# GpSimd's order in the token loop: the first norm's root before the seventh scatter of rows instead of before the eighth

## The diff under test

The first norm's root moves one scatter forward in GpSimd's order: six scatters, the root, two scatters, where it was seven, the root, one. No instruction is added or removed.

```diff
                 if s:
                     row_tails(it)
-                    send(it, 0, 2 * KT - 1)
+                    send(it, 0, 2 * KT - 2)
                 if b:
                     power(it, 0)
                 if s:
-                    send(it, 2 * KT - 1, 2 * KT)
+                    send(it, 2 * KT - 2, 2 * KT)
```

## The computation

```python
# layer 0, x of (4, 256, 64, 64)
x = x + conv_attention(group_norm(x))        # 3x3 neighbourhood, softmax over 9 keys
# layer 1, tokens t of (4, 4096, 256)
t = tokens(x)
t = t + windowed_gate(layer_norm(t))         # first norm; g = sigmoid(Wg tanh(Wp x + bp)),
                                             # sum of g*x over 64 tokens / sum of g
t = t + moe(layer_norm(t))                   # second norm; top 2 of 8 experts, gelu between two matmuls
x = from_tokens(t)
```

## The kernel as it stood

| | |
|---|---|
| median of 3 runs | 1400.17 us (1398.71 to 1403.78) |
| profiled execution: its own time, its span | 1404.9 us, 1403.1 us |
| PE busy | 1202.3 us (86%) |
| DVE (VectorE) busy | 1119.3 us (80%) |
| ACT (ScalarE) busy | 1012.8 us (72%) |
| POOL (GpSimd) busy | 774.6 us (55%) |
| scatters of rows, L1556, 256 | 260.8 us busy, 1019 ns each |
| roots, L1532, 64 | 101.7 us busy, 1590 ns each, idle before them 232.3 us |
| mean granted clock of TensorE | 0.939 |

### Its profile

One profiled execution on the slowest core, in us unless ns is written; L12 is line 12 of the kernel. 1 busy time (PEld: TensorE's weight loads), 2 busy tenths in 40 slices (PEclk: granted clock), 3 DMA queues, 4 the chain that ended last, 5 costly groups with the idle time before them and its releaser, 6 DMA issues. The chain is left out here.

```text
span 1403.1 us, 28775 instructions
## 1 busy us (share of the span) xinstructions
PE 1202.3 (86%) x7937; PEld 1081.7 (77%) x7937; DVE 1119.3 (80%) x4241; ACT 1012.8 (72%) x2186; POOL 774.6 (55%) x964
## 2 busy tenths in 40 slices
PE   4699988889888989888898728999999999999983
PEld 3588878778787878787888627888898999998872
DVE  5488877788787878676888788778898999998982
ACT  1488777687777777776887747667777888887852
POOL 2124656656655666566566555545565555555560
PEclk9999999999999999999999958999999999999995
DMA  8614243343424131222221119766899999999977
GB/s 273 213 55 126 85 130 111 119 122 103 135 89 136 56 96 55 88 62 73 77 70 43 55 60 340 277 213 211 268 330 329 320 348 341 350 342 319 340 257 273
DMA packets 132524, 255.78 MB, mean 182 GB/s; under 512 B 41488, under 2 KB 54800, under 8 KB 132112
## 3 DMA queue, kind: packets, MB, share of 16 engines
q1 hardware_dynamic: 97744, 165.57, 37.0%
q0 software_dynamic: 25920, 71.60, 13.7%
q10 hardware_dynamic: 8704, 16.78, 3.3%
HBM read 120.27 MB, written 100.68 MB: 157 GB/s over the span
## 5 line engine op out<-in xcount | busy, mean ns | idle before, releaser
L1834 POOL DMA_INDIRECT answers<-yy,dest_i x284 | 290.5, 1023 | 221.5 <-DVE yy L1988 124.1
L1556 POOL DMA_INDIRECT sent<-tn,slot_s x256 | 260.8, 1019 | 95.2 <-issue 68.8
L1532 POOL TENSOR_TENSOR rs<-ve,halves 128x4 f32<-128x4 f32 x64 | 101.7, 1590 | 232.3 <-DVE ve L1227 232.3
L786 PE MATMUL m_bank<-wvo,band 128*128 128x258 f32 x792 | 140.4, 323 | 57.6 <-ACT vv L962 45.5
L1885 PE MATMUL s_bank<-band,hh 128*128 x568 | 166.3, 293 | 9.3 <-issue 5.6
L786 PEld LDWEIGHTS m_bank<-wvo,band 128*128 128x128 f32 x792 | 117.1, 208 | 70.2 <-ACT vv L962 51.9
L1885 PE MATMUL s_bank<-w_s,hh 128*128 x568 | 159.4, 281 | 1.6 <-issue 1.6
L1885 PE MATMUL s_bank<-band,hl 128*128 x568 | 159.3, 281 | 1.1 <-issue 0.9
L1970 ACT ACTIVATE zz<-xin 128x256 f32<-128x256 f32 x284 | 147.8, 601 | 11.5 <-issue 7.9
L1936 ACT ACTIVATE hid<-m_bank,b_all 128x512 f32<-128x512 f32 x142 | 93.3, 684 | 85.5 <-remote 62.9
L818 PE MATMUL o_bank<-vv,at 128*128 128x256 f32 x512 | 134.1, 384 | 17.4 <-issue 9.7
(11 more groups left out here) (256 smaller groups left out, 3380.1 us busy)
## 6 DMA issues: line engine op xcount, KB each, us to landing
xin<-sent SPq DMA_DIRECT2D x71, 524.0 KB
got<-answers SPq DMA_DIRECT2D x64, 512.0 KB
w1hs<-rT SPq DMA_DIRECT2D x71, 256.0 KB
w1ls<-w_s SPq DMA_DIRECT2D x71, 256.0 KB
xs<-in_x SPq DMA_DIRECT2D x32, 512.0 KB, 9.2
raw<-in_x SPq DMA_DIRECT2D x32, 512.0 KB, 3.9
out_x<-tn ACTq DMA_DIRECT2D x32, 512.0 KB
answers<-yy,dest_i POOLq DMA_INDIRECT x284
```

The lines of the kernel that those rows point to most:

```text
L786: last = eng.matmul(dst, lhs(i, c), rhs(j, c), start=(n == 0), stop=(n == len(passes) - 1))
L1532: eng.tensor_tensor(rs[:, n, :], ve[:, n, :], halves[:, 0, 0:KT], ALU.pow).then_inc(root.sem, 1)
L1556: eng.indirect_dma_start(sent, bass.IndirectOffsetOnAxis(slot_s[:, par, j, k:k + 1], 0), tn[:, par, k, :], None).then_inc(scattered[par], 16)
L1834: eng.indirect_dma_start(answers, bass.IndirectOffsetOnAxis(dest_i[:, at_ % RING, k:k + 1], 0), yy[:, slot, k, :], None).then_inc(rows_out ...
```

## Timing with the edit

The edit saved 3.3% of the run time.

The changed kernel took 1357.13 us (median of 10 runs, 1348.8 to 1363.4), the kernel before 1401.56 us (10 runs, 1394.39 to 1413.8). The ratio is 0.967, with a 95% interval of 0.963 to 0.971: faster by 44 us, where no difference was forecast. The order of instructions on TensorE, VectorE, ScalarE and SyncE is the same in both; only GpSimd's differs.

A forecast was written before the change was run, and what follows sets the result against it. The prediction took the first loop's chain through VectorE, ScalarE and TensorE as the bound, with GpSimd mostly waiting. 31 blocks times 0, less at most 1.3 us, from 1400.2 us gave 1400.0 us, between 1396.5 and 1404 us.

The forecast's parts named there:

- GpSimd only waits there, so moving its work is worth 31 times 0: First norm's root in the first loop: GpSimd idles until VectorE writes the variance, so 31 blocks gain 0 each.
- the one at 806.22 us: Root near the loop's end that followed the seventh scatter with no idle time; could begin up to 1.26 us sooner.
- The chain that was named: First loop: VectorE writes the variance, GpSimd takes the root, VectorE scales with it, ScalarE normalizes.
- The second root still starts on time: Second norm's root, behind two scatters: the moved scatter takes 1.26 of 1.72 us idle, leaving 0.46 us.
- A later scatter holds nothing up: Scatter moved behind the root lands some 4 us later; its tile's memory is wanted back only two blocks later.
- Two scatters on end beside VectorE's work could cost more than the room they have: Slower case behind the first root: 0.8 us over the 1.72 us, 32 times, 26 us, giving 1426 us; slower chance 0.04.

## Review

### Why the prediction was wrong

**The main cause.** In the token loop GpSimd scatters rows, one scatter each 1.26 us. When many run on end, the signals by which TensorE tells that a matmul is done come late. The latest of a block was 1.18 us late on average behind five scatters, 2.31 behind six, 3.49 behind seven, 5.13 behind eight, and 0.02 us in blocks without scatters; beyond five, each further scatter added 1.1 to 1.6 us. VectorE and ScalarE sit idle for results that are there, and the first norm's variance, the root and the whole pipeline come that much later. Moving one scatter behind the root made a run of seven on end (a "burst") one of six. The block went from 24.08 to 22.41 us, 45 us over the 27 blocks measured, against 44 us of gain in all.

**What shows it.** Five scatters ahead of the root gave a ratio of 0.949, the changed kernel's six 0.967, eight 1.031. With all seven left ahead of the root and 2 us of useless work put behind the third, the kernel took 0.953 of the time before. That parts the number on end from the number ahead of the root, and from GpSimd's load. It is no pure count, though: another kernel with seven on end, its scatters starting 0.8 us sooner, had its signals 4.03 us late.

**"GpSimd only waits there, so moving its work is worth 31 times 0": this step failed.** The rows were read rightly, but for one place: the root waited for VectorE in 62 of 64 cases, and of the two others the forecast named only the one at 806.22 us; the one at 479.38 us, 0.02 us behind a scatter that took 2.31 us, is worth some 1.3 us more by the same sum, nothing beside 44. After the change the first norm's root still starts 3.82 us behind the burst on average, where it was 4.24 us. The conclusion was wrong. The idle time showed that the root couldn't start sooner than its variance; it didn't show that the variance was free of what GpSimd did just before. The chain that was named (VectorE, GpSimd, VectorE, ScalarE) was never followed back from the variance. It would have led to a VectorE instruction ahead of which the engine had sat idle for 2.73 us, for a matmul that the profile has ended 3 us earlier, with the releaser "remote" (none that the profile shows), while GpSimd ran its scatters. Such waits on TensorE's results came to 96.5 us between 130 and 730 us, and to 44.2 us after the change.

**"The second root still starts on time": right.** In the block shown, GpSimd's idle time before it fell from 1.72 to 0.44 us, where 0.46 us was worked out; on average over the loop it fell from 1.9 to 0.85 us.

**"A later scatter holds nothing up": right.** No wait on the rows' arrival appeared in the token loop.

**"Two scatters on end beside VectorE's work could cost more than the room they have": didn't happen.** Both took what scatters take, 1.04 and 0.96 us. Even with three behind the root the kernel was faster (ratio 0.949).

**The first explanation behind the result failed too.** It said that a block is the time to the first scatter, plus the burst, plus a fixed 4.2 us, as the two traces fit to 0.2 us. A pause of 1.04 us ahead of the burst should have brought back 30 us and brought back 7 to 12 (1364.2 us, against 1357.1 us for the changed kernel and 1352.2 us with the same pause behind the burst), and shortening GpSimd's work ahead of seven scatters by 0.8 us gained nothing (ratio 1.004, where 0.983 was expected). Where the burst lies matters much less than how many scatters it has on end.

**The clock's share.** TensorE was granted 1.2 GHz for 81.7 us of 27 blocks before and for 20.4 us after; it fell behind stretches in which TensorE had stood idle for these waits (in one block its signals were held until 644.4 us, TensorE was busy for 2.51 of the 4.90 us from 640.7 to 645.6 us, and from 645.6 to 652.5 us it ran at 1.2 GHz). It isn't the first cause, since the lost time shows without it: among blocks with no time at half clock, those of the kernel with five on end took 21.38 us and those behind six 22.1 to 22.3 us. It adds to it, and how much isn't settled. A straight line through the 216 blocks of the eight kernels gives 0.68 us for each us that the signals are late and 0.35 us for each us at half clock; by it, an estimate, the two make up about half of the gain each (0.68 x 1.18 = 0.80 and 0.35 x 2.27 = 0.79 us of 1.67 us in a block). But the two go together, and a line through the 27 blocks of the kernel before alone gives 0.10 and 0.46 us; its four blocks with no half clock took 22.37 us, its other 23 took 24.4 us on average, with signals 2.57 and 3.65 us late. So the clock's share may well be larger.

**What stays open.** Why TensorE's signals are held. It isn't the loading of TensorE's instructions: of the 27 blocks before, eight had no instruction transfer during the burst, and their signals were 3.36 us late against 3.31 to 3.94 us in the others. Nor does it look like a backlog of the scatters' data: over these 27 blocks the last packets ended at most 1.7 us behind the seventh scatter. In the block shown the held signals came at about the time when the last scatter's packets ended (668.0 us), so the two may share a way, but no run took the scatters' signals or data away alone, or put another kind of DMA in their place.

### What to carry to other kernels

Idle time of an engine ahead of a wait says that the wait wasn't its fault at that place; it doesn't say that what the engine did before was free. Follow the awaited value back: a reader of PSUM that starts microseconds after the modelled end of its matmul, with a releaser that the profile can't name, is being held up by something else, here a long run of indirect DMAs. Where a trace shows that, try spreading such DMAs: other work of the same engine between them, three or four on end (as measured here), even if that engine is then idle less.

### What the runs showed of the hardware that was not expected

- Indirect DMAs issued on end by GpSimd delay TensorE's semaphores: 1.2, 2.3, 3.5 and 5.1 us for five, six, seven and eight on end, and 0.9 us for three and four with a pause of about 2 us between. The Trainium skill, SBUF — State Buffer, Who interferes with whom, states that "DMA never contends with a compute engine". It speaks of SBUF's ports, and no run here shows a DMA and an engine contending there; but the time at which TensorE's results could be used did depend on the DMAs issued beside it, by what way isn't known.
- The signals come in a bunch: three matmul groups of 0.4 us and more each were signalled within 0.12 us (667.95, 668.01 and 668.07 us). So it looks as if the work was done in time and only the telling was late. VectorE's, ScalarE's and GpSimd's own signals weren't late beside the same scatters. The expert loop of the kernel before, where GpSimd scatters answers, has such late signals too (52 of 102 by over 0.5 us between 860 and 1000 us); what they cost there no run shows.
- A root takes 2.28 us on GpSimd where a VectorE instruction with two SBUF inputs runs beside it (`band` L1379, which the timeline of before has for 1.55 us from 647.11 us) and 1.04 us elsewhere. The same section of the Trainium skill says that such an instruction contends with a GpSimd instruction that reads SBUF; the trace agrees.
